# The opening of cross attention: two mask rows spread by a product, constant products, a new order of loads, and the other groups' normalised rows and queries placed later

### Which function is being tuned?

```python
def _L0_xattn_ref(x, y, mask, wq, bq, wk, bk, wv, bv, wo, bo):
    q = split_heads(x @ wq.T + bq)          # 16 heads of 8
    k = split_heads(y @ wk.T + bk)          # y: 257 context rows
    v = split_heads(y @ wv.T + bv)
    scores = jnp.einsum('bhqd,bhkd->bhqk', q, k) / np.sqrt(D_K)
    scores = scores + (1.0 - mask[:, None, None, :]) * -10000.0
    attn = jax.nn.softmax(scores, axis=-1)
    z = jnp.einsum('bhqk,bhkd->bhqd', attn, v)
    return z.transpose(0, 2, 1, 3).reshape(b, -1, d) @ wo.T + bo
...
x = x + _L0_xattn_ref(_layernorm(x, axis=-1), ctx_1024, mask_BxS2_ff1, ...)
x = x + _L0_attn_ref(_layernorm(x, axis=-1), ...)
...
```

### What was edited?

Two rows of the mask are loaded as one row of 514 numbers on one partition, multiplied by a column of ones on TensorE and scaled by ScalarE from the bank; before, all masks came as loads repeated over 128 partitions. TensorE gets ten products of ones before its first transpose and four more behind the second key product. The loads are reordered: the first group's keys go on both queues, the last two small weight loads leave ScalarE's queue, and all but one piece of the row vectors moves behind the big weight load. VectorE spreads two of group 0's four queries later, takes the statistics of groups 1 to 3 one place later, and normalises their rows behind the second maximum of the third sequence. TensorE turns those rows in the first half of place 1, and computes their queries behind the scores of the fourth sequence. In the windowed attention a signal of GpSimd is dropped, and VectorE waits for the next one instead.

```diff
@@ -260,7 +260,8 @@
 
     GROUP_TOKENS = BG * S
     REST = GROUPS - 1
-    TURN_REST, QUERY_REST, BIAS_AT, LAST_AT = 0, 1, 4, 5
+    SPREAD_ROWS = 2
+    TURN_REST, QUERY_REST, BIAS_AT, LAST_AT = 1, 1, 4, 5
...
@@ -338,9 +343,10 @@
 
         if step.first:
             norm.rstd_on_gpsimd(pool, 0, shared["minus_half"])
-            for s in range(2):
-                pool.wait_ge(shared["mask_loaded"][s], 16)
-                scale_mask(s, 1)
+            for s in range(BG):
+                if s == SPREAD_ROWS:
+                    pool.wait_ge(shared["mask_loaded"][1], 16)
+                    scale_mask(SPREAD_ROWS, BG - SPREAD_ROWS)
                 pool.wait_ge(shared["keys_t_loaded"][s], 16)
                 subtract_last(s, 1)
 
...
             nc.gpsimd.tensor_tensor(norm.rstd[:, 1:GROUPS, 0], norm.variance[:, 1:GROUPS, 0],
                                     shared["minus_half"][:, 0:1].broadcast_to([P, REST]),
                                     ALU.pow).then_inc(norm.rstd_done, REST)
-            pool.wait_ge(shared["mask_loaded"][2], 16)
-            scale_mask(2, 2)
-            for s in range(2, BG):
-                pool.wait_ge(shared["keys_t_loaded"][s], 16)
-                subtract_last(s, 1)
         g = group_at(p, -3)
         if half == 0 and g and g.n >= 1:
 
             if g.n >= 2:
-                pool.wait_ge(shared["mask_loaded"][g.n + 2], 16)
+                pool.wait_ge(shared["mask_loaded"][g.n + 1], 16)
                 scale_mask(g.n * BG, BG)
             pool.wait_ge(shared["keys_t_loaded"][BG + g.n - 1], 16)
+            if g.n == 1:
+                pool.wait_ge(xn_done, GROUPS)
             if g.n >= 2:
                 pool.wait_ge(v_product, (g.n - 1) * BG)
...
@@ -426,14 +429,60 @@
             nc.tensor.matmul(key_bank[:, 0:KEYS], weight("xa_k"), keys_t[:, s * KEYS:(s + 1) * KEYS],
                              start=True, stop=True).then_inc(k_product, 1)
 
+        def sum_values(s):
+
+            pe.wait_ge(p_copied, 2 * s + 2)
+            pe.wait_ge(v_copied, s + 1)
+            if s == 0:
+                pe.wait_ge(q_copied, 1)
+            elif s % BG == 0:
+                pe.wait_ge(z_collapsed, s // BG * HG)
+            at = s % BG * P
+            for c in range(CHUNKS):
+                for i in range(NHG):
+                    dims = slice(i * GROUP_DIMS, (i + 1) * GROUP_DIMS)
+                    mm = nc.tensor.matmul(z[dims, at:at + P], v[:, s % 2, c * D + i * GROUP_DIMS:c * D + (i + 1) * GROUP_DIMS],
+                                          probs_t[s % 2][:, i, c, :], start=(c == 0), stop=(c == CHUNKS - 1))
+            mm.then_inc(pv_done, 1)
+
+        def score(s):
+
+            pe.wait_ge(k_copied, s + 1)
+            if s < BG:
+                pe.wait_ge(q_spread, s + 1)
+            if s > 0:
+                pe.wait_ge(maxed, s * NHG)
+            if s % BG == 0 and s > 0:
+                pe.wait_ge(rest_spread, s // BG)
+            for i in range(NHG):
+                dims = slice(i * GROUP_DIMS, (i + 1) * GROUP_DIMS)
+                mm = nc.tensor.matmul(scores[i][:, 0:KEYS], q_blocks[dims, s, :, :].rearrange("p h q -> p (h q)"),
+                                      k_t[dims, s % 2, :], start=True, stop=True)
+            mm.then_inc(scored, 1)
+
+        def spread_mask(s):
+
+            nc.tensor.matmul(spread_bank(s)[:, 0:KEYS], shared["ones"][0:1, 0:P],
+                             shared["mask_row"][0:1, s * KEYS:(s + 1) * KEYS], start=True, stop=True).then_inc(mask_spread, 1)
+
+        def stay_awake(bank, count):
+
+            for i in range(count):
+                nc.tensor.matmul(bank[:, 0:P], shared["ones"][:, 0:P], shared["ones"][:, 0:P], start=True, stop=True)
+
         if step.first:
-            key(0)
+            pe.wait_ge(shared["minus_half_set"], 3)
+            stay_awake(z, 10)
 
             pe.wait_ge(shared["params"], 16)
             pe.wait_ge(xn_done, 1)
             nc.tensor.transpose(front[:, 0:P], xn[:, 0, :], const["identity"]).then_inc(xn_turned, 1)
+            key(0)
             pe.wait_ge(xn_copied, 1)
             nc.tensor.matmul(front[:, P:2 * P], weight("xa_q"), xn_t[:, 0:P], start=True, stop=True).then_inc(q_product, 1)
+            pe.wait_ge(shared["mask_loaded"][0], 16)
+            for s in range(SPREAD_ROWS):
+                spread_mask(s)
...
@@ -468,12 +517,12 @@
             turn(p, 0)
             if p + 3 < B:
                 key(p + 3)
+            if p == TURN_REST:
+                pe.wait_ge(xn_done, GROUPS)
+                for n in range(1, GROUPS):
+                    mm = nc.tensor.transpose(z[:, (n - 1) * P:n * P], xn[:, n, :], const["identity"])
+                mm.then_inc(xn_turned, 1)
         if half == 1 and 0 <= p < B:
-            if p == QUERY_REST:
-
-                pe.wait_ge(xn_copied, 2)
-                nc.tensor.matmul(z[:, 0:REST * P], weight("xa_q"), xn_t[:, P:GROUPS * P],
-                                 start=True, stop=True).then_inc(q_product, 1)
...
-        s = p - 1
-        if half == 1 and 0 <= s < B:
-
...
+        if half == 1 and p == QUERY_REST:
+            score(p + 2)
+            pe.wait_ge(xn_copied, 2)
+            nc.tensor.matmul(z[:, 0:REST * P], weight("xa_q"), xn_t[:, P:GROUPS * P],
+                             start=True, stop=True).then_inc(q_product, 1)
+            sum_values(p - 1)
+        elif half == 1:
+            if 0 <= p - 1 < B:
+                sum_values(p - 1)
+            if 0 <= p + 2 < B:
+                score(p + 2)
         if half == 1 and p < 0:
             key(p + 3)
-        if half == 1 and p == TURN_REST:
-            pe.wait_ge(xn_done, GROUPS)
-            for n in range(1, GROUPS):
-                mm = nc.tensor.transpose(z[:, (n - 1) * P:n * P], xn[:, n, :], const["identity"])
-            mm.then_inc(xn_turned, 1)
+        if half == 1 and p == -2:
+            pe.wait_ge(mask_scaled, SPREAD_ROWS)
+            stay_awake(turned, 4)
...
@@ -543,6 +570,11 @@
...
                                  turned, ACT.Copy).then_inc(p_copied, 1)
 
+        if step.first:
+            for s in range(SPREAD_ROWS):
+                act.wait_ge(mask_spread, s + 1)
+                nc.scalar.activation(mask_add[:, s * KEYS:(s + 1) * KEYS], spread_bank(s)[:, 0:KEYS], ACT.Identity,
+                                     bias=shared["masked_out"][:, 0:1], scale=-10000.0).then_inc(mask_scaled, 1)
...
@@ -554,7 +586,7 @@
                 last = nc.scalar.activation(probs[s % 2][:, i, :], masked[s % 2][:, i, :], ACT.Exp,
                                             bias=neg_max[:, s, i:i + 1], scale=-1.0, accum_out=den[:, s, i:i + 1])
             last.then_inc(exped, 1)
-        if p == TURN_REST and half == 1:
+        if p == TURN_REST and half == 0:
             act.wait_ge(xn_turned, 2)
             nc.scalar.activation(xn_t[:, P:GROUPS * P], z[:, 0:REST * P], ACT.Copy).then_inc(xn_copied, 1)
...
@@ -565,7 +597,10 @@
 
             if i == 0:
                 dve.wait_ge(scored, s + 1)
-                dve.wait_ge(mask_ready, masks_before(s))
+                if s < SPREAD_ROWS:
+                    dve.wait_ge(mask_scaled, s + 1)
+                else:
+                    dve.wait_ge(mask_ready, masks_before(s))
...
@@ -633,7 +668,7 @@
             nc.vector.tensor_copy(xn_t[:, 0:P], front[:, 0:P]).then_inc(xn_copied, 1)
             copy_key(0)
             dve.wait_ge(q_product, 1)
-            for b in range(BG):
+            for b in range(BG // 2):
                 spread_query(b)
...
@@ -664,6 +699,9 @@
                 maximum(s, 1)
             if p == -1 or p == 0:
                 copy_key(p + 2)
+            if p == TURN_REST:
+                for n in range(1, GROUPS):
+                    norm.rows_on_vector(dve, xn[:, n, :], x, n).then_inc(xn_done, 1)
...
@@ -671,27 +709,10 @@
             if scored_now:
                 maximum(s, 2)
                 maximum(s, 3)
-            if p == QUERY_REST:
-                dve.wait_ge(q_product, 2)
-                nc.vector.tensor_scalar(q_t[:, :, :].rearrange("p b q -> p (b q)"), z[:, 0:REST * P],
-                                        column("xa_bq"), -QK_SCALE, ALU.add, ALU.mult).then_inc(q_copied, 1)
...
-            if p == TURN_REST:
-                for n in range(1, GROUPS):
-                    norm.rows_on_vector(dve, xn[:, n, :], x, n).then_inc(xn_done, 1)
...
             if p == -1:
+                for b in range(BG // 2, BG):
+                    spread_query(b)
+            if p == 0:
 
                 dve.wait_ge(shared["x_rest_loaded"], 16)
...
+            if 0 <= p < B:
+
+                dve.wait_ge(v_product, p + 1)
+                if p >= 2:
+                    dve.wait_ge(pv_done, p - 1)
+                nc.vector.tensor_copy(v[:, p % 2, :], front[:, 0:CHUNKS * D]).then_inc(v_copied, 1)
+            if 0 <= p < B - 3:
+                copy_key(p + 3)
+            if p == QUERY_REST:
+                dve.wait_ge(q_product, 2)
```

(88 more changed lines are left out.)

12 lines of the change are left out of this document (removed).

### What does the profiler show before the change?

How to read it: one execution, slowest core, us unless ns; L and a number is a source line. 1 busy time by engine, 2 the same in 40 slices (tenths; PEclk the granted TensorE clock), 3 DMA queues, 4 the chain that set the end, 5 groups by cost and what they waited for, 6 DMA issues and landing times.

```text
span 173.2 us, 4838 instructions; the slowest of 8 cores (170.7 to 173.2 us)
## 1 busy us (share of the span) xinstructions
PE 147.9 (85%) x1624; PEld 112.2 (65%) x1624; DVE 133.0 (77%) x511; ACT 109.7 (63%) x341; POOL 60.3 (35%) x112
## 2 busy tenths in 40 slices
PE   0769599999999999857878879899999888889992
PEld 0337567768777766635656556668777576679992
DVE  1466747788887986399789899999878746479894
ACT  0255469887998898617766456556597574574440
POOL 1127254094583050413004432247550656420000
PEclk9999789999999999999999999999999999999999
DMA  4598888999500000000000000000000000000011
GB/s 119 101 296 180 193 270 296 324 246 283 212 6 2 4 0 4 2 4 0 0 6 0 6 0 0 4 2 0 4 0 4 0 4 0 4 0 4 0 30 30
DMA packets 5367, 11.42 MB, mean 66 GB/s; under 512 B 608, under 2 KB 3552, under 8 KB 5216
## 3 DMA queue, kind: packets, MB, share of 16 engines
q1 hardware_dynamic: 4336, 10.34, 20.8%
q10 hardware_dynamic: 1008, 0.79, 2.0%
HBM read 10.86 MB, written 0.26 MB: 64 GB/s over the span
## 4 chain that ended last, share of the span: by engine, by line
PE 51%; DVE 26%; issue 9%; ACT 7%; POOL 3%; DMA 2%; DVEq 0%; ACTq 0%; POOLq 0%
PE all_banks L412 9%; PE all_banks L524 6%; PE all_banks L426 6%; PE all_banks L509 5%; PE all_banks L1828 5%; PE all_banks L1842 4%; PE all_banks L491 4%; DVE attention_k_blocks L1017 3%; DVE attention_maxima L1039 2%; DMA all_keys_t<-in_ctx_t_dram 2%; DVE attention_shifted L1049 2%; PE all_banks L1572 1%; ACT gelu_hidden L1590 1%; DVE xa_xn L238 1%; PE all_banks L882 1%
## 5 line engine op out<-in xcount | busy, mean ns | idle before, releaser
L554 ACT ACTIVATE xa_probs<-xa_masked,xa_neg_max 128x257 f32<-128x257 f32 x64 | 31.8, 501 | 0.7 <-DVE xa_neg_max L571 0.7
L571 DVE CUSTOM_DVE_ANT_0 xa_masked<-all_banks,xa_mask 128x257 f32<-128x257 f32 x64 | 24.4, 421 | 7.7 <-PE all_banks L524 7.7
L543 ACT ACTIVATE xa_probs_t<-all_banks 128x512 f32<-128x512 f32 x32 | 18.9, 590 | 10.7 <-PE all_banks L412 10.0
L412 PE MATMUL all_banks<-all_constants,xa_probs 128*128 128x128 f32 x128 | 21.1, 289 | 1.1 <-ACT xa_probs_t L543 1.0
L412 PEld LDWEIGHTS all_banks<-all_constants,xa_probs 128*128 128x128 f32 x128 | 14.7, 147 | 5.2 <-issue 4.4
L426 PE MATMUL all_banks<-all_keys_t,all_matrices 128*128 128x257 f32 x32 | 12.5, 480 | 4.2 <-DMA all_keys_t<-in_ctx_t_dram 4.2
L524 PE MATMUL all_banks<-xa_k_t,xa_q_blocks 32*128 32x257 f32 x128 | 12.5, 462 | 2.0 <-DVE xa_neg_max L571 1.4
L388 POOL TENSOR_TENSOR xa_own_inv<-xa_inv_den,all_constants 128x512 f32<-128x512 f32 x4 | 4.2, 1049 | 25.0 <-DVE xa_inv_den L709 25.0
L1828 PE MATMUL all_banks<-late_x_t,all_matrices 128*128 128x256 f32 x40 | 11.9, 388 | 0.5 <-ACT moe_gate L1857 0.5
L554 ACT ACTIVATION_READ_ACCUMULATOR xa_probs<-xa_masked,xa_neg_max 128x1 f32 x64 | 12.2, 191 | 0.0
L491 PEld LDWEIGHTS all_banks<-all_matrices,xa_ctx_diff 128*128 128x128 f32 x64 | 10.0, 202 | 1.7 <-issue 0.8
(11 more groups left out here) (243 smaller groups left out, 375.2 us busy)
## 6 DMA issues: line engine op xcount, KB each, us to landing
all_matrices<-in_matrices_dram SPq DMA_DIRECT2D x1, 2756.5 KB, 23.1
all_keys<-in_ctx_rows_dram SPq DMA_DIRECT2D x4, 512.0 KB, 17.6
all_keys_t<-in_ctx_t_dram SPq DMA_DIRECT2D x3, 514.0 KB, 11.9
xa_mask<-in_mask_dram SPq DMA_DIRECT2D x3, 514.0 KB, 16.2
all_keys_t<-in_ctx_t_dram ACTq DMA_DIRECT2D x4, 128.5 KB, 7.8
all_rows<-in_rows_dram SPq DMA_DIRECT2D x1, 384.5 KB, 12.9
xa_mask<-in_mask_dram SPq DMA_DIRECT2D x2, 128.5 KB, 7.6
xa_mask<-in_mask_dram SPq DMA_DIRECT2D x1, 257.0 KB, 9.8
```

The source lines that it names most:

```text
L412: mm = nc.tensor.transpose(turned[:, at:at + P], probs[s % 2][:, 2 * part + i, c * P:(c + 1) * P], const["identity"])
L543: nc.scalar.activation(probs_t[s % 2][:, 2 * part:2 * part + 2, :, :].rearrange("p i c k -> p (i c k)"), turned, ACT.Copy).then_inc(p_copi ...
L554: last = nc.scalar.activation(probs[s % 2][:, i, :], masked[s % 2][:, i, :], ACT.Exp, bias=neg_max[:, s, i:i + 1], scale=-1.0, accum_out=d ...
L571: nc.vector.tensor_tensor_reduce(masked[s % 2][:, i, :], scores[i][:, 0:KEYS], mask_add[:, s * KEYS:(s + 1) * KEYS], 1.0, BIG, ALU.add, AL ...
```

### How fast was the old version?

| what | value |
|---|---|
| time, median of 3 | 175.23 us (174.94 to 175.34) |
| the profiled execution: its time, its span | 175.05 us, 173.2 us |
| spans of the 8 cores | 170.7 to 173.2 us |
| PE busy | 147.9 us, 85% of the span |
| DVE busy | 133.0 us, 77% |
| ACT busy | 109.7 us, 63% |
| POOL busy | 60.3 us, 35% |
| transfers | 11.42 MB, mean 66 GB/s |

### What was expected?

Behind 24 us TensorE works with hardly a gap, so time won in the opening should reach the end. Terms: 2.5 + 2.5 - 0.6 = 4.4 us at the fourth scores; predicted 171.0 us, range 169.3 to 174.2.

### What happened to the run time?

The kernel now needs 1.2% more time.

The changed kernel takes 176.98 us (median of 6 runs, 176.41 to 178.70) against 175.19 us for the kernel before beside it (6 runs, 173.95 to 175.95). The ratio is 1.0121, 95% interval 1.0092 to 1.0150: slower by 1.2%, where 171.0 us was forecast. In some executions the cores of one half of the chip show a lower granted clock and take longer whatever the kernel (in one, cores 0 to 3 had 0.83 and took 187.0 to 189.4 us); the ratios here leave such executions out.

The account below looks back on a forecast made before the run.

Parts of the forecast that it names:

- sum of 4.4 us: Opening up to the fourth scores: 2.5 us for TensorE's clock plus 2.5 us for rows and queries, less 0.6 us.
- The ones: Before the first transpose: products of ones hold TensorE at its upper clock level from about 6 us on, winning 2.5 us.
- The 0.6 us for the spread products and the ones: Cost before the first scores: about 0.4 us for the spread products and perhaps 0.2 us for the ones.
- The other groups' rows and queries: Ahead of the fourth scores: scores before queries, normalising behind two maxima, statistics no longer before the second maxima; 2.5 us won.
- The feared wait of GpSimd: GpSimd's preparation waits for the last bias load at 41.55 us; an earlier pipeline uses up 2.45 us slack, may lose a little.
- The forecast's way to the slower side: Opening: ones and spread products at lower level delay first scores, clock falls in gaps, GpSimd holds group 1; 176.0 us; slower 0.09.

### Why was the prediction wrong?

The forecast was 171.0 us, from a sum of 4.4 us won by the time of the fourth scores; the kernel became 1.2% slower (176.98 us). The main cause of the slowdown is one line: on ScalarE's queue the 2 KB mask row is now issued between the first weights and the first sequence's keys. With that load put behind those keys and nothing else touched, the kernel takes 172.46 us, ratio 0.9839 (0.9780 to 0.9897) instead of 1.0121.

**The first keys' arrival was left out of the sum.** The forecast began its sum at 5 to 6 us and had no term for the start of the first key product. It started at 7.35 us on average instead of 5.03 us, and at up to 8.16 us. Of these 2.3 us, 1.5 us go with the row (5.83 us with the row behind the keys); the other 0.8 us remain, where the key product now stands behind the first transpose. The load was issued 0.56 us later, at 1.72 us instead of 1.16 us, and then took 6.3 us on the slowest core's chain, where it took 2.9 us on the core with the earliest keys before. The row loaded alone, unused, in the kernel before moved the first key product to 7.59 us, so the new place of the other key loads is not needed to explain it. The step that failed: a load of 2 KB was counted as free, though the load behind it opens the chain.

**The ones: right mechanism, lost to the late load.** The forecast said that products of ones would hold TensorE at its upper level from about 6 us on and give 2.5 us, out of 8.6 us of products on the chain (that count reaches to 16.3 us; from 5 to 15.5 us, as it was put, it is 8.2 us). They do raise it: the transpose at 5.37 us takes 0.30 us. But on core 3 TensorE then idles 2.49 us for the keys, and the granted clock in the stretches of that core (PE, PEld, DVE, ACT, POOL busy, then PEclk) falls to one half, which is the 1.2 GHz level:

```profile
4.00:8.00 4.00, 1.41 (x9) 1.06 (x8) 0.70 (x3) 0.61 (x2) 0.55 (x1) 0.97 0.89 170
8.00:16.00 8.00, 7.84 (x30) 6.06 (x34) 3.51 (x14) 3.14 (x10) 2.97 (x5) 0.50 0.65 187
```

The Trainium skill (TensorE: Matmul & The Clock Gate, "Part 1: The HAM clock gate") says that the clock has just these two levels and falls to the lower when the array has been idle; the 1.20 us behind the gap against 0.65 us without it agree. The fall does not always stand right at the gap: on core 7, with a gap of 2.27 us, the key product still took 0.67 us and the scores behind it 1.22 us. Where the keys came at 5.66 us, on core 1 of the changed kernel, the products stayed at the upper level and the span was 168.5 us. The term itself was too small: with the mask row behind the keys, leaving the ones out moved the ratio from 0.9839 to 1.0096 and the fifth scores from 23.38 to 26.91 us, so the ones are worth 3.5 us there, not 2.5 us. The late row took back 3.56 us at the fifth scores (26.94 less 23.38 us), of which 1.52 us is the later first key product. The other 2.0 us I put down to the fallen clock; no run isolates them, but two cores of the changed kernel bear it out: cores 3 and 7 both start the first key product at 8.16 us, core 3 stays at the lower level until about 17 us and core 7 until 13.6 us, and their fifth scores start at 29.22 and 26.45 us.

**The 0.6 us for the spread products and the ones: too small.** At the lower level the products that spread the mask held the slowest core's chain for 1.58 us and 0.25 us, where 0.4 us was counted, and the four later products of ones for 1.71 us; at the upper level, on core 1, the spreading held its chain for 0.64 us. Most of the later ones fill a wait: without them TensorE idles 1.35 us there for VectorE. From the second key product to the second scores it is 2.87 us with them on core 3 and 2.58 us without them, so they cost some 0.3 us where the level has fallen.

**The other groups' rows and queries: wrong.** The forecast counted 2.5 us for them at the fourth scores. The fourth scores do follow the third by 3.8 us instead of 5.4 us on average. But the queries' product and VectorE's copy, 0.86 and 0.63 us, and the sums of the first sequence now stand between the fourth and the fifth scores, which follow at 5.5 us instead of 3.2 us. From the third to the fifth it is 9.3 us instead of 8.7 us: a loss of 0.6 us, not a gain. The sum stopped at the wrong place, one sequence ahead of where the moved work lands.

It also rested on core 4 of the kernel before, where the fourth scores came 7.8 us behind the third; on the other seven cores it was 4.6 to 6.1 us. That core was a special case in two ways. The normalising took 2.19 us there and 2.21 us on core 2, but 0.85 to 0.93 us on four cores and 1.47 and 1.67 us on the last two; after the change it takes 0.86 us on all eight. And TensorE, idle for 1.94 us meanwhile, lost its upper level, as the stretches of core 4 before the change show (the granted clock is the third number from the end):

```profile
16.00:20.00 4.00, 2.06 (x18) 1.49 (x18) 3.72 (x10) 1.57 (x5) 1.89 (x1) 0.93 0.83 180
20.00:24.00 4.00, 4.00 (x25) 3.04 (x27) 1.54 (x7) 2.14 (x7) 0.25 (x1) 0.64 0.92 232
```

So part of the block that the forecast wanted to remove, and of the 1.24 us that it read for the queries, was the lower level: the queries' product took 1.45 us on core 4 and 0.81 us on core 2, where TensorE was idle for 1.96 us and kept its level.

**Without the ones the rest of the change loses.** With the row behind the keys and no ones, the fifth scores come at 26.91 us against 25.85 us before, and the ratio is 1.0096 (1.0055 to 1.0137). So the change is, at the fifth scores: everything but the ones and the row's place +1.1 us, the ones -3.5 us, the row ahead of the keys +3.6 us, together +1.1 us (26.94 less 25.85 us). These are steps from one kernel to the next, so they add up by construction, and each holds only in this order.

**Even with the keys on time the sum is near only where it stops.** With the mask row behind the keys, the fourth scores come 4.75 us earlier than before (17.88 against 22.63 us), close to the forecast's 4.4 us, and 172.46 us lies in its range. The terms were not right: the ones gave 3.5 us of it and all the rest together 1.2 us, where the forecast had 2.5 us and 1.9 us. One sequence later only 2.5 us are left (23.38 against 25.85 us), and about that much, 2.6 us, is what the kernel gained.

**The feared wait of GpSimd did not come here; it came in the faster kernel.** The forecast said that GpSimd's preparation waits for a late load and that an earlier pipeline would use its slack up. In the changed kernel the preparation began at 40.41 us without waiting for a load, where it had waited 2.35 us before. With the mask row behind the keys it waited 4.67 us on the slowest core, and its next work followed without slack:

```profile
39.62 0.61 POOL L1158 TENSOR_SCALAR cm_weights<-all_matrices,all_constants 128x128 f32<-128x128 f32 x1 [4.67 <-DMA all_distance_bias<-in_window_bias_dram]
...
43.83 1.05 POOL L391 TENSOR_TENSOR xa_own_inv<-xa_inv_den,all_constants 128x512 f32<-128x512 f32 x1
```

The chain stayed on TensorE there, so this reading was right and cost next to nothing. The forecast's way to the slower side, at 176.0 us, named the ones and spread products at the lower level and the clock falling in the gaps, which is part of what happened; what opened the gap, the late load, it did not name.

**What stays open.** That 2 KB on one partition, issued ahead of the keys, holds the core's transfers at 24 to 137 GB/s for half a microsecond, and delays the keys by about 2 us rather than by its 0.56 us of issue, is shown; why is not. Nor is it shown why core 1 was spared: its transfers fell to 105 GB/s like the others' and moved 226 GB/s in the next half microsecond, where core 3 moved 42 GB/s. The time of the row alone in the kernel before was not told apart from no change (ratio 1.0054, 0.9992 to 1.0115); the shift of its starts was.

### What carries over to other kernels?

When a change adds a small load, look at what stands behind it in its queue, and price the load that opens the chain before any product; here two lines swapped were worth 2.8% (ratio 1.0121 against 0.9839). Products that only keep TensorE's clock up pay if real work follows them closely: on the seven cores of the changed kernel that then idled for 0.67 to 2.49 us the level fell, on the one that idled for 0.29 us it stayed. A short gap is no promise either way, as the cases below show. So a late operand can cost twice: its own delay and the level of the products behind it. Sum moved work up to the point where both orders have done the same work, and over all cores, not on the one core whose page is shown; a block that is long on one core may be long for a reason of that core.

### What did the runs show of the hardware that was not expected?

- A 2 KB load to one partition, issued ahead of a 128.5 KB load on the same queue, moved the start of the work that needs the latter from 5.03 to 7.59 us, with the transfers at 75 and 41 GB/s in the two half microseconds from 3.0 us, where the kernel before moved 284 and 121 GB/s (on different cores).
- Two 128.5 KB loads issued by ScalarE instead of SyncE cost 8 us (172.46 to 180.53 us): the last load of ScalarE's queue, 64 KB, landed after 15.8 us instead of 7.8 us.
- The same idle time did not always cost the level. With the mask row behind the keys one core idled for 1.20 us ahead of its transpose and kept the level, where 0.67 us cost it on a core of the changed kernel. In the kernel before, TensorE was idle for 1.94 us on core 4 and for 1.96 us on core 2 in the same place; behind it the product of the queries took 1.45 us on the one and 0.81 us on the other.
- The record of the granted clock does not always show the lower level. Core 3 of the changed kernel has 0.50 from 8 to 16 us; core 0 has 1.00 there, with the same products at the same 1.2 us. The durations tell the level.
